# Windowed attention: q and k of an image in one pair of projections on two row tiles

## The diff under test

q and k: one weight holds q in one half of its columns and k in the other. The image on rows 0 to 63 and the one on rows 64 to 127 get a 64-row matmul each, into two banks. The second bank is also that of v, and y moves from there to the banks of the scores. ScalarE copies k first (two instructions of 64 partitions), then q (two of 64 partitions, where it was two of 128). `hid_sc` and `act_hid` have two buffers each. The widening of the layer norm's rstd goes from ScalarE to GpSimd, one half of the attention output's transfer from ScalarE's queue to SyncE's. v is put in one transfer a step and fetched in four, where it was two and eight. In `mask_k` and `weigh` the heads are interleaved in the layout.

```diff
+        XT, VK, TB, SC, OB, HB = 0, 2 * BANK, 3 * BANK, 4 * BANK, 6 * BANK, 7 * BANK
+        QK = (BANK, VK)
@@ sync
-                    sp.dma_start(view(kmask[j], 32 * h, 32, h * QCOLS, (1, QCOLS)),
-                                 view(knat[j], 32 * h, 32, 0, (1, QCOLS))).then_inc(k_in[j][q], 16)
+                    sp.dma_start(bass.AP(kmask[j], (h * HEADS + h) * QCOLS, [[HEADS * HEADS * QCOLS, 32], [1, QCOLS]]),
+                                 bass.AP(knat[j], h * QCOLS, [[HEADS * QCOLS, 32], [1, QCOLS]])).then_inc(k_in[j][q], 16)
+                dst = bass.AP(v_scr[q], 0, [[VROW, GP], [(GP + 1) * VROW, 2], [1, VROW]])
+                sp.dma_start(dst, view(vnat[q], 0, GP, 0, (VROW, 2), (1, VROW))).then_inc(v_put[q], 16)
-                    for h in range(HEADS):
+                    for hp in range(2):
+                        src = bass.AP(v_scr[q], (hp * (GP + 1) + g * 45) * VROW,
+                                      [[IMGS * HD, VPAIR], [10 * VROW, 4], [1, IMGS * HD]])
             def iteration(i, par):
+                if runs(i, par, LAG_AV + 1):
+                    put_o(i, par, LAG_AV + 1, 1)
...
                 if runs(i, par, LAG_PROJ):
-                    put_v(i, par, 0)
+                    mask_k(i, par, 0)
...
-                    mask_k(i, par, 0)
-                    put_v(i, par, 1)
+                    put_v(i, par)
                     mask_k(i, par, 1)
@@ gpsimd
+            def widen_rstd(i, par):
+                pool.wait_ge(ln_rstd_ready, steps(i, par, LAG_HID))
...
+                                        view(nought, 0, PART, 0, (0, PARTS * 4), (0, HID)), ALU.add).then_inc(ln_wide_ready, 1)
                 for w in range(2):
+                    for hh in range(2):
+                        ins = nc.gpsimd.tensor_tensor(
+                            view(wgt[j], 0, P, w * PAIRS * P + 4 * w + hh, (VPAIR, 16), (10, 3), (2, 3)),
@@ scalar
-                for e in range(2):
-                    ins = nc.scalar.activation(view(qbd[j], 0, P, e * UNIT, (120, 8), (30, 4), (1, UNIT)),
-                                               view(ps, 0, P, QK, (45, 8), (10, 4), (1, UNIT)),
-                                               ACT.Identity, scale=img_mask[:, e:e + 1])
+                for e in (1, 0):
+                    nc.scalar.activation(view(qbd[j], 64 * e, 64, e * UNIT, (120, 8), (30, 4), (1, UNIT)),
+                                         view(ps, 64 * e, 64, QK[e], (45, 8), (10, 4), (1, UNIT)),
+                                         ACT.Copy, scale=0.25).then_inc(q_copied[j][e], 1)
-                nc.scalar.activation(knat[j][:, :], ps[:, QK:QK + QCOLS], ACT.Copy).then_inc(k_copied[j], 1)
+                for e in (1, 0):
+                    ins = nc.scalar.activation(knat[j][64 * e:64 * e + 64, :], ps[64 - 64 * e:128 - 64 * e, QK[e]:QK[e] + QCOLS],
+                                               ACT.Copy)
+                ins.then_inc(k_copied[j], 1)
             def gelu(i, par):
-                after(act, y_done[1], steps(i, par, LAG_OUT, 1))
+                after(act, y_done[1], steps(i, par, LAG_OUT, 2))
@@ vector: add_y(i, par, 1) moves ahead of invert(i, par, 1)
-                after(dve, gelu_done, steps(i, par, LAG_HID, 1))
+                after(dve, gelu_done, steps(i, par, LAG_HID, 2))
@@ tensor
+            def project_qk(i, par, j):
                 pe.wait_ge(x_normed[j], steps(i, par, LAG_PROJ))
+                after(pe, q_copied[1 - j][0], steps(i, par, LAG_PROJ, 1 - j))
                 after(pe, k_copied[1 - j], steps(i, par, LAG_PROJ, 1 - j))
+                pe.wait_ge(v_copied[j], steps(i, par, LAG_PROJ))
+                for e in range(2):
+                    rows = slice(64 * e, 64 * e + 64)
+                    ins = nc.tensor.matmul(ps[:, QK[e]:QK[e] + QCOLS], wqk_s[rows, :],
+                                           xn[1 - par][rows, j * QCOLS:(j + 1) * QCOLS], start=True, stop=True)
             def project_v(i, par, j):
-                after(pe, y_added[1 - j], steps(i, par, LAG_OUT, 1 - j))
+                after(pe, q_copied[1 - j][1], steps(i, par, LAG_PROJ, 1 - j))
+                after(pe, k_copied[1 - j], steps(i, par, LAG_PROJ, 1 - j))
             def scores(i, par, j):
+                after(pe, y_added[1 - j], steps(i, par, LAG_OUT, 1 - j))
             def output(i, par, u):
-                pe.wait_ge(v_copied[u], steps(i, par, LAG_PROJ))
+                pe.wait_ge(shifted[u], steps(i, par, LAG_SCORE))
+                after(pe, y_added[1 - u], steps(i, par, LAG_OUT, 1 - u))
             def iteration(i, par):
                 for r in range(4):
+                    if runs(i, par, LAG_AV):
+                        turn_w(i, par, r)
...
-                            project_q(i, par, j)
-                        if runs(i, par, LAG_AV):
-                            turn_w(i, par, r)
+                            project_qk(i, par, j)
...
-                        if runs(i, par, LAG_PROJ):
-                            project_k(i, par, j)
```

More of the change, by code:

```diff
@@ L3, with build_windowed_attention @@
 from contextlib import ExitStack
-def build_windowed_attention(nc, x, wq, wk, wv, bias_tab, w1_rows, b1, ln_g, ln_b, w2_rows, b2, consts, out):
+def build_windowed_attention(nc, x, wqk, wv, bias_tab, w1_rows, b1, ln_g, ln_b, w2_rows, b2, consts, out):
     fp32 = mybir.dt.float32
@@ L28, in build_windowed_attention @@
     ECOLS = PAIRS * 2 * HEADS * 2 * NT
+    VPAIR = 2 * HD
+    VROW = 2 * IMGS * HD
     TCOLS = 288
@@ L34, in build_windowed_attention @@
     HALF = NT * C * NWIN
-    LAG_PROJ, LAG_SCORE, LAG_AV, LAG_HID, LAG_OUT = 1, 2, 3, 5, 6
+    LAG_PROJ, LAG_SCORE, LAG_AV, LAG_HID, LAG_RES, LAG_OUT = 1, 2, 3, 5, 5, 6
+    FIRST = 8
     x_v = x.rearrange("(n m) r c f -> n (r c) m f", m=IMGS)
     out_v = out.rearrange("(n m) r c f -> n (r c) m f", m=IMGS)
-    v_scr = [nc.dram_tensor(f"v_scr{q}", [GP, IMGS * C], fp32, kind="Internal") for q in range(2)]
+    v_scr = [nc.dram_tensor(f"v_scr{q}", [2, GP + 1, 2 * IMGS * HD], fp32, kind="Internal") for q in range(2)]
     o_scr = [nc.dram_tensor(f"o_scr{q}", [2, NT * C, NWIN], fp32, kind="Internal") for q in range(2)]
@@ L60, in build_windowed_attention @@
         gn_tick = sb("gn_tick", 1)
+        nought = sb("nought", 1)
         gn_mean = sb("gn_mean", 8)
@@ L67, in build_windowed_attention @@
         kmask = [sb(f"kmask{j}", HEADS * QCOLS) for j in range(2)]
-        vnat = [sb(f"vnat{j}", 8 * C) for j in range(2)]
+        vnat = [sb(f"vnat{q}", IMGS * C) for q in range(2)]
         vc = [sb(f"vc{q}", 4 * IMGS * HD) for q in range(2)]
@@ L79, in build_windowed_attention @@
         hid_sq = sb("hid_sq", HCOLS)
-        hid_sc = sb("hid_sc", HCOLS)
-        act_hid = sb("act_hid", HCOLS)
+        hid_sc = [sb(f"hid_sc{q}", HCOLS) for q in range(2)]
+        act_hid = [sb(f"act_hid{q}", HCOLS) for q in range(2)]
         ln_var = sb("ln_var", PARTS * 4)
@@ L87, in build_windowed_attention @@
         minus_half = sb("minus_half", IMGS)
-        wq_s = sb("wq_s", P)
-        wk_s = sb("wk_s", P)
+        wqk_s = sb("wqk_s", P)
         wv_s = sb("wv_s", P)
@@ L93, in build_windowed_attention @@
         one_hot32 = cst[0:96, P:2 * P]
[L94 to L97, removed]
+        blocks = cst[:, 2 * P:2 * P + 4]
+        head_mask = cst[:, 4 * P + 20:4 * P + 24]
+        order = [cst[:, 2 * P + 20 + w * P:2 * P + 20 + (w + 1) * P] for w in range(2)]
         one_hot = sb("one_hot", P, bf16)
@@ L116, in build_windowed_attention @@
         ps = ctx.enter_context(nc.psum_tensor("ps", [P, 8 * BANK], fp32))
-        XT, QK, VY, SC, TB, OB, HB = 0, BANK, 2 * BANK, 4 * BANK, 5 * BANK, 6 * BANK, 7 * BANK
+        XT, VK, TB, SC, OB, HB = 0, 2 * BANK, 3 * BANK, 4 * BANK, 6 * BANK, 7 * BANK
+        QK = (BANK, VK)
         GN_AT, VAR_AT = XT + HCOLS, HB + HCOLS
         weights_in = sem("weights_in")
+        v_pad = sem("v_pad")
         zeroed = sem("zeroed")
@@ L127, in build_windowed_attention @@
         k_in = [[sem(f"k_in{j}{q}") for q in range(2)] for j in range(2)]
-        v_put = [[sem(f"v_put{j}{q}") for q in range(2)] for j in range(2)]
+        v_put = [sem(f"v_put{q}") for q in range(2)]
         v_in = [[sem(f"v_in{g}{q}") for q in range(2)] for g in range(2)]
@@ L141, in build_windowed_attention @@
         x_normed = [sem(f"x_normed{j}") for j in range(2)]
-        q_done = [sem(f"q_done{j}") for j in range(2)]
-        q_copied = [sem(f"q_copied{j}") for j in range(2)]
-        k_done = [sem(f"k_done{j}") for j in range(2)]
+        qk_done = [sem(f"qk_done{j}") for j in range(2)]
+        q_copied = [[sem(f"q_copied{j}{e}") for e in range(2)] for j in range(2)]
         k_copied = [sem(f"k_copied{j}") for j in range(2)]
@@ L171, in build_windowed_attention @@
         y_added = [sem(f"y_added{u}") for u in range(2)]
-        NWEIGHTS = 12
+        NWEIGHTS = 11
         def steps(i, par, lag, less=0):
@@ L199, in whole @@
         def whole(eng, iteration):
```

(136 more changed lines are left out.)

38 lines of the change are left out of this document (8 added, 30 removed).

## The program it belongs to

```python
xn  = group_norm(x, groups=32)
qkv = einsum('bhwc,oc->bhwo', xn, w_qkv)          # q, k, v by windows and heads
attn = softmax(q @ k^T * 16**-0.5 + bias)          # 9x9 in each window and head
out = attn @ v                                     # windows, scatter-added on the canvas
h1  = canvas @ w1^T + b1
h1  = layer_norm(h1) * ln_g + ln_b
y   = x + gelu(h1) @ w2^T + b2
```

## Baseline

| what | value |
|---|---|
| time, median of 3 runs (lowest to highest) | 9498.14 us (9488.09 to 9498.30) |
| profiled execution: own time, span | 9501.18 us, 9499.4 us |
| one step, span / 512 | 18.55 us |
| PE (TensorE matmul) busy | 9298.8 us, 98% |
| PEld (weight load) busy | 7580.1 us, 80% |
| DVE (VectorE) busy | 8099.0 us, 85% |
| ACT (ScalarE) busy | 7560.7 us, 80% |
| POOL (GpSimd) busy | 4798.2 us, 51% |
| granted TensorE clock | 0.998 |
| DMA packets, moved | 4215498, 1744.91 MB |

### Its profile

How to read it: one execution, slowest core, us unless ns; L and a number is a source line. 1 busy time by engine, 2 the same in 40 slices (tenths; PEclk the granted TensorE clock), 3 DMA queues, 4 the chain that set the end, 5 groups by cost and what they waited for, 6 DMA issues and landing times.

```text
span 9499.4 us, 484917 instructions
## 1 busy us (share of the span) xinstructions
PE 9298.8 (98%) x190464; PEld 7580.1 (80%) x190464; DVE 8099.0 (85%) x28705; ACT 7560.7 (80%) x14330; POOL 4798.2 (51%) x4115
## 2 busy tenths in 40 slices
PE   8999999999999999999999999999999999999999
PEld 6888888888788878888888888888888888888887
DVE  7888888888888888888888888888888888888887
ACT  6888888888788887888888888788888877878887
POOL 4555555555555545555555555555555555555554
PEclk9999999999999999999999999999999999999999
DMA  5777777777777777777777777777777777777776
GB/s 149 185 185 184 185 186 185 186 185 186 184 185 186 184 184 185 185 185 185 185 186 185 184 185 184 185 186 186 185 185 186 186 184 184 184 184 186 185 185 170
DMA packets 4215498, 1744.91 MB, mean 184 GB/s; under 512 B 3403680, under 2 KB 4149792, under 8 KB 4215456
## 3 DMA queue, kind: packets, MB, share of 16 engines
q1 hardware_dynamic: 3003040, 1442.21, 59.2%
q10 hardware_dynamic: 1212416, 302.12, 14.8%
HBM read 894.05 MB, written 660.60 MB: 164 GB/s over the span
## 4 chain that ended last, share of the span: by engine, by line
PE 50%; SPq 33%; DMA 10%; issue 5%; ACT 1%; DVE 0%; POOL 0%; POOLq 0%; ACTq 0%; DVEq 0%
SPq L255 10%; DMA kmask<-knat 10%; PE ps L723 10%; SPq L277 9%; PE ps L698 6%; PE ps L683 5%; PE ps L668 5%; PE ps L711 5%; PE ps L673 4%; PE ps L736 4%; PE ps L764 4%; PE ps L656 3%; SPq L265 2%; PE ps L744 2%; SPq L247 2%
## 5 line engine op out<-in xcount | busy, mean ns | idle before, releaser
L331 POOL TENSOR_TENSOR gn_rstd<-gn_var,minus_half 128x4 f32<-128x4 f32 x1024 | 1034.7, 1010 | 3990.2 <-DVE gn_var L546 3990.2
L723 PEld LDWEIGHTS ps<-turned,vd 128*64 128x64 f32 x65536 | 2080.0, 138 | 594.4 <-ACT turned L408 517.2
L723 PE MATMUL ps<-turned,vd 128*64 128x36 f32 x65536 | 2287.2, 227 | 1.8 <-ACT turned L408 1.8
L408 ACT ACTIVATE turned<-ps 64x288 f32<-64x288 f32 x4096 | 1719.2, 420 | 92.5 <-PE ps L711 46.2
L339 POOL TENSOR_TENSOR wgt<-prob,total 128x288 f32<-128x288 f32 x2048 | 1420.4, 715 | 666.8 <-DVE total L577 666.8
L591 DVE TENSOR_SCALAR vd<-vc,cst 128x512 f32<-128x512 f32 x4096 | 1696.8, 476 | 0.0
L382 ACT ACTIVATE qbd<-ps,cst 128x480 f32<-128x480 f32 x2048 | 1267.8, 674 | 195.9 <-PE ps L668 195.9
L698 PEld LDWEIGHTS ps<-kmask,qbd 128*32 128x32 f32 x65536 | 962.6, 109 | 500.7 <-DMA kmask<-knat 315.0
L554 DVE TENSOR_SCALAR xn<-ps,gn_mean,gn_rstd 128x90 f32<-128x90 f32 x4096 | 1219.3, 360 | 141.0 <-POOL gn_rstd L331 141.0
L711 PE MATMUL ps<-cst,wgt 128*128 128x128 f32 x8192 | 1297.4, 280 | 0.0
L698 PE MATMUL ps<-kmask,qbd 128*32 128x60 f32 x65536 | 1122.0, 220 | 146.5 <-DMA kmask<-knat 141.3
(11 more groups left out here) (68 smaller groups left out, 14171.5 us busy)
## 6 DMA issues: line engine op xcount, KB each, us to landing
o_scr<-att ACTq DMA_DIRECT2D x2048, 144.0 KB, 3.6
canvas<-o_scr SPq DMA_DIRECT2D x512, 576.0 KB, 6.0
vc<-v_scr SPq DMA_DIRECT2D x4096, 60.0 KB, 2.2
v_scr<-vnat SPq DMA_DIRECT2D x1024, 180.0 KB, 3.4
kmask<-knat SPq DMA_DIRECT2D x4096, 45.0 KB, 4.1
xin<-in_x SPq DMA_DIRECT2D x512, 320.0 KB, 3.7
xres<-in_x SPq DMA_DIRECT2D x512, 320.0 KB, 3.2
out_y<-xres SPq DMA_DIRECT2D x512, 320.0 KB, 3.6
```

The lines of the kernel that those rows point to most:

```text
L408: ins = nc.scalar.activation(view(turned[r], 64 * g, 64, g * NT, (TCOLS, 2), (2 * NT, 16), (1, NT)), view(ps, 64 * g, 64, TB, (144, 2), (N ...
L723: ins = nc.tensor.matmul(ps[64 * e:64 * e + 64, to:to + 36], vd[r // 2][:, at:at + C], view(turned[r], 0, P, ((k * 4 + a) * 2 + e) * 18, ( ...
```

## On the chip

The edit saved 1.2% of the run time.

The changed kernel takes 9385.19 us, median of 4 runs (9381.73 to 9388.64), against 9498.22 us before (9488.09 to 9498.66): a ratio of 0.9884, 95% interval 0.9866 to 0.9901. That is 1.2% faster, 113 us, where 498 us were forecast; the time lies 5 us above the range.

The account below looks back on a forecast made before the run. The prediction took TensorE to bound the kernel, with SyncE's queue close behind. From 9498 us it took 388 us for overlapping q and k products and 110 us for earlier masked k, giving 9000 us, range 8700 to 9380 us.

Parts of the forecast that it names:

- TensorE bounds the step: Whole step: TensorE, busy 98% of the span, sets the time; a microsecond less there and on SyncE's queue saves nearly one.
- The widening of the layer norm's rstd leaves ScalarE: On ScalarE: moving the widening away takes 0.51 us a step off that engine.
- The two products of a half shrink from 1.51 to 1.13 us: On TensorE: q and k products on two row tiles overlap partly, saving 0.38 us a half step, 388 us over 1024.
- Masked k lands earlier: SyncE's queue loses four fetches and one put of v, gains two output transfers; 110 of the scores' 141 us wait goes.
- ScalarE comes out about even: ScalarE gains 0.47 us a half for the second k copy, loses 0.51 us a step and one half's transfers.
- The sum: Whole kernel: 9498 - 388 - 110 = 9000 us.
- The way to slower: TensorE waits on shared banks for ScalarE's copies and VectorE's additions, 0.6 us a half, 614 us: about 9720 us; slower 0.11.

## Afterwards

### Why the prediction was wrong

The direction was right (9000 us forecast, 9385 us measured, 9498 us before) and the size was not. The main cause is that VectorE's square of the group norm's deviation, four columns wide, is held until GpSimd has finished adding b2: its mean rose from 162 to 668 ns, it lies on the chain that ends in the transpose of x, and TensorE waited 386.1 us for that chain. With one factor of the square read from PSUM instead of SBUF, and nothing else taken away, the hold is gone and the changed kernel takes 9049.59 us.

- *TensorE bounds the step, so a microsecond off it is worth nearly one until ScalarE or VectorE takes over.* This step failed. VectorE's chain took over at once, and not through its 85% of busy time: the second half's square, which before began at or just behind the end of GpSimd's addition, now began inside it. The end of the addition then set the end of the square, and what TensorE saved ahead of it was lost. With products that use all 128 rows, 0.40 us longer in each half, the kernel took 9390 us, no more than with the row tiles; without the hold the same lengthening cost 170 us. Without the hold TensorE is busy for 99% of the span, and this step of the forecast holds again.
- *The widening of the layer norm's rstd leaves ScalarE, 0.51 us a step less.* The forecast counted this as a relief of ScalarE and put its cost on GpSimd at nothing. It takes 0.82 us a step there, ahead of the weights and the addition of b2. With the widening alone back on ScalarE the kernel took 9133.90 us, and the square's mean was 389 ns.
- *The two products of a half shrink from 1.51 to 1.13 us, 388 us in all.* Mis-sized, and the saving has two sources where the forecast had one. The chain before shows what a half took (start us, us, what):

```profile
5000.94 0.80 PE ps L668 x2
5001.74 0.44 PE ps L711 x4
5002.19 0.12 PE ps L662 x2
...
5003.34 0.64 PE ps L673 x2
```

The products q (line 668) and k (673; 0.71 us in the other half, 0.68 us in the mean), the transposes of the weights between them (711) and the pair matmul (662) took 0.80 + 0.44 + 0.12 + 0.68 = 2.04 us. After the change they take 0.59 + 0.81 + 0.32 = 1.72 us: 0.32 x 1024 = 328 us. With full-row products in the new order they take 0.59 + 1.21 + 0.13 = 1.93 us. So 0.11 us of the 0.32 us comes with the new order, and 0.21 us, or 215 us in all, from the row tiles; without the hold the tiles measured 170 us. The overlap was partial, as forecast: 0.81 us against 1.21 us is a ratio of 0.67, and the output product that the forecast read had 0.60 / 0.88 = 0.68 (the forecast modelled it as three turns of four, 0.75). What it left out is that the instructions around the products pay: the transposes take 0.59 us instead of 0.44 us in the new order, with either kind of product, and the pair matmul 0.32 us behind row tiles.
- *Masked k lands earlier, 110 of 141 us.* The scores' wait is gone altogether. Which change to SyncE's queue did it, no run separates.
- *ScalarE comes out about even.* Near: a copy of k took 465 ns, where 0.47 us were forecast, ScalarE's busy time rose by 243 us, and TensorE waited for ScalarE for less than 10 us in all. SyncE's queue waited 1563.6 us for the copies of k, which held up nothing: the scores waited for no masked k.
- *The sum.* 9498 - 328 - 141 = 9029 us is what the rows give with the sizes corrected; without the hold, 9050 us were measured. The term left out cost 336 us.
- *The way to slower, waits on the shared banks.* It did not happen: TensorE waited 4.5 us for v's copy and 0.9 us for y. The addition of y moved forward on VectorE saw to the latter: with it moved back behind the second normalise alone, the wait for y was 606.7 us and the kernel took 9689 us, near the 9720 us that the forecast gave for such waits.

The Trainium skill bears on the hold, in its page "SBUF — State Buffer": the section "Who interferes with whom" says that a VectorE instruction with two SBUF inputs contends with a GpSimd instruction that reads SBUF, and the section "Summary: rules for kernel authors" that "the second one to issue **fully blocks** until the first finishes". The trace agrees: the square with both factors in SBUF ended about 0.02 us after the addition each time that it began during one, and with one factor in PSUM it took at most 165 ns beside the same addition. That this operation would meet the addition had to be read from the timeline, where before the change as little as 0.02 us lay between them.

### What to carry to other kernels

Before an engine's work is moved or shortened, look in the timeline at which small VectorE operations with two SBUF operands lie on a chain, and at how close GpSimd's long operations come to them: a gap of hundredths of a microsecond, as here, can close with any change of order. The profile counts the hold as busy time, so the sign to look for is not a wait but a longer mean at the same instruction count, and a maximum far above the median (here 1345 and 164 ns). Putting one operand in PSUM freed the square here at the cost of one small instruction. When a large saving on the bounding engine moves the time little, lengthen that engine's work again: if the time doesn't change, the saving was swallowed, and the place to look is what ends at a fixed time behind it.

### What the runs showed of the hardware

Two 64-row products of 360 columns, in two banks, took 0.81 us where the same work on 128 rows in sequence took 1.21 us: a saving of a third, not of half. The matmul behind them pays for it: the pair matmul took 0.32 us behind row tiles and 0.12 to 0.14 us behind full-row products, so about 0.20 us of the 0.40 us came back. The Trainium skill's page "TensorEngine Tiling (Array Packing)", section "Key Properties", states that a change of tiling mode drains TensorE; the 0.20 us agree with that, though these runs don't show the drain itself.

With GpSimd's addition of b2 moved behind the second half's rstd, VectorE's widening of v, with one SBUF tensor, a mask column and an SBUF output, took 2.60 us beside GpSimd's weights and 1.65 us elsewhere, and the weights 2.26 instead of 1.71 us: there both engines were drawn out, over several instructions each.
